# A post-LN layer with a Haar-product attention and a gated FFN: the projection moved to the Haar domain of x in groups of 512 tokens, and tokens on partitions from W_out on

**Trace summary.** The page is one execution under the profiler, slowest core; times in us unless marked ns, Lnnn a source line. Parts: engine busy times, 40 slices in busy tenths (PEclk is TensorE's granted clock), DMA queues, the critical chain, the costliest instruction groups (busy, mean ns, idle before and its releaser), DMA issues.

```text
span 781.2 us, 9313 instructions; the slowest of 8 cores (776.7 to 781.2 us)
## 1 busy us (share of the span) xinstructions
PE 711.7 (91%) x3200; PEld 316.5 (41%) x3200; DVE 310.2 (40%) x523; ACT 193.7 (25%) x295; POOL 66.3 (8%) x115
## 2 busy tenths in 40 slices
PE   1699999986778999999999999999999999999980
PEld 0244444432333444444444444444444444444430
DVE  0258868756756522122121235333412112122546
ACT  1244334241333211111111232231111111123220
POOL 2011110000000111011200101001111011000000
PEclk9799999997979999999999999999999999999985
DMA  8844435443203222222243438123332225243513
GB/s 226 272 68 81 83 60 107 113 139 83 67 1 108 80 61 75 81 81 81 67 175 122 159 125 241 55 81 110 107 95 68 81 81 189 82 162 122 175 54 107
DMA packets 34509, 84.52 MB, mean 108 GB/s; under 512 B 4768, under 2 KB 4768, under 8 KB 33440
## 3 DMA queue, kind: packets, MB, share of 16 engines
q0 software_dynamic: 21696, 60.82, 27.2%
q1 hardware_dynamic: 12768, 23.11, 9.9%
HBM read 54.56 MB, written 10.49 MB: 83 GB/s over the span
## 4 chain that ended last, share of the span: by engine, by line
PE 83%; DVE 7%; DMA 4%; issue 3%; ACT 2%; SPq 0%; DVEq 0%; ACTq 0%
PE pb L340 43%; PE pb L356 21%; PE pb L286 12%; DMA t_X<-x 4%; PE pb L256 3%; PE pb L259 2%; DVE t_ybf L444 2%; PE pb L273 1%; DVE t_ntmpb L444 1%; ACT t_etmp L407 1%; DVE t_ntmp L444 1%; DVE t_s L444 1%; DVE t_x L444 0%; DVE t_ysq L444 0%; ACT t_rr L377 0%
## 5 line engine op out<-in xcount | busy, mean ns | idle before, releaser
L340 PE MATMUL pb<-t_x,t_wgu 128*128 128x512 bf16 x1536 | 333.6, 380 | 5.8 <-DVE t_x L444 4.8
L340 PEld LDWEIGHTS pb<-t_x,t_wgu 128*128 128x128 bf16 x1536 | 150.7, 98 | 188.4 <-issue 8.6
L356 PE MATMUL pb<-t_h,t_wd 128*128 128x512 bf16 x768 | 166.4, 379 | 2.0 <-DVE t_h L444 2.0
L444 DVE TENSOR_TENSOR t_h<-pb,t_sg 128x512 bf16<-128x512 f32 x96 | 66.2, 691 | 234.0 <-PE pb L340 230.4
L420 ACT ACTIVATE t_sg<-pb 128x512 f32<-128x512 f32 x96 | 57.1, 597 | 254.1 <-PE pb L340 254.1
L356 PEld LDWEIGHTS pb<-t_h,t_wd 128*128 128x128 bf16 x768 | 75.0, 98 | 93.1 <-issue 3.0
L286 PE MATMUL pb<-t_xbf,t_wst 128*128 128x512 bf16 x448 | 96.9, 379 | 0.0
L233 POOL DMA_DIRECT2D t_wgu<-wgu x48 | 33.8, 706 | 396.6 <-PE pb L340 285.8
L286 PEld LDWEIGHTS pb<-t_xbf,t_wst 128*128 128x128 bf16 x448 | 43.8, 98 | 53.0 <-issue 0.4
L395 ACT ACTIVATE t_qv<-pb,t_bias 128x512 bf16<-128x512 f32 x64 | 42.2, 689 | 67.7 <-PE pb L286 54.1
L298 PE MATMUL pb<-t_mix,t_wo 128*128 128x512 bf16 x256 | 56.4, 379 | 0.2 <-DVE t_mix L444 0.2
(11 more groups left out here) (47 smaller groups left out, 292.2 us busy)
## 6 DMA issues: line engine op xcount, KB each, us to landing
t_wgu<-wgu POOLq DMA_DIRECT2D x48, 512.0 KB, 3.7
t_wd<-wd POOLq DMA_DIRECT2D x32, 768.0 KB, 4.5
t_wo<-wos SPq DMA_DIRECT2D x32, 256.0 KB, 3.3
t_X<-x SPq DMA_DIRECT2D x4, 1024.0 KB, 19.4
t_X<-x POOLq DMA_DIRECT2D x4, 1024.0 KB, 23.4
y<-t_y2a SPq DMA_DIRECT2D x8, 512.0 KB, 4.2
y<-t_y2b SPq DMA_DIRECT2D x8, 512.0 KB, 3.2
t_wst<-wq POOLq DMA_DIRECT2D x8, 256.0 KB, 5.9
```

Of the source, the lines that this page charges most:

```text
L340: i = e.matmul(pb[bank], wgu[n % 3][:, u * 1024 + 128 * k:u * 1024 + 128 * (k + 1)], x1[:, k * TOK + g * TG:k * TOK + (g + 1) * TG], start ...
L356: i = e.matmul(pb[n % 4], wd[n % 4][:, 128 * k:128 * (k + 1)], h[:, k * 1024 + gi * TG:k * 1024 + (gi + 1) * TG], start=(k == 0), stop=(k ...
L444: return e.tensor_tensor(out=out, in0=in0, in1=in1, op=op)
```

**Old kernel.**

- times of 3 runs: 802.02, 809.78 and 782.39 us
- profiled execution: time, span of its slowest core: 782.85 us, 781.2 us
- TensorE busy (3200 matmuls): 711.7 us, 91%
- VectorE / ScalarE / GpSimd busy: 310.2 / 193.7 / 66.3 us
- mean granted TensorE clock of that core: 0.962
- 0 to 37 us: TensorE busy, granted clock, DMA share: 14.1 us; 1.00 then 0.79; 0.81 then 0.98
- 145 to 250 us: TensorE busy: 82.8 of 105 us
- 250 to 690 us: TensorE busy: 437.0 of 440 us
- 760 to 781 us: TensorE busy: 3.0 of 21 us

**Reference program.**

```python
# x: (2, 8192, 1024); H = 16 heads, Dh = 64, M = 3 levels; v is the third part of W_qkv
qkv = x @ W_qkv.T + b_qkv;  q, v = first and last 1024 columns, split by heads
cq, cv = _haar_wavedec(q, 3), _haar_wavedec(v, 3)      # [a3, d3, d2, d1] along the tokens
# one level: d = (even - odd) / sqrt(2), a = (even + odd) / sqrt(2)
prod = [cq[j] * wq[j] * (cv[j] * wv[j]) for j in range(3)] + [cq[3] * cv[3]]
a = prod[0]
for d in prod[1:]:
    a = _haar_idwt_step(a, d)                          # inverse transform, 3 levels
x1 = layernorm(x + (a @ W_out.T + b_out))              # over the 1024 features
h  = silu(x1 @ w_gate.T / 127) * (x1 @ w_up.T / 127)   # 3072 hidden, integer weights
y  = layernorm(x1 + h @ w_down.T / 127)
```

**Patch.** Each core's tokens are ordered on the host so that in a group of 512 the Haar partners are 256, 128 and 64 columns apart. The forward transform is linear and runs along tokens, so it is applied to x (`haar`, on VectorE, fp32 in and bf16 out) in place of q and v, and the projection multiplies the transformed x, one group of 512 tokens at a time. ScalarE scales q by the level weights (`q_out`), VectorE multiplies with v from PSUM (`product`) and runs the inverse (`inverse`). wq and wv stay in SBUF for the 4 groups. W_out and down take the activations as the stationary operand, so that 128 tokens lie on partitions; LayerNorm is `bn_stats`/`bn_aggr` along the free axis and one ScalarE pass with a scale and a bias per partition, with no stats matmuls. x is loaded a second time with tokens on partitions for the residual, GpSimd adds b_out to it, and x1 is turned back to features on partitions by 8 TensorE transposes for each 128 tokens. W_out of the tiles of 128 tokens is issued between projection chunks, from the twelfth on, and between the first gate/up chunks. The two halves of the FFN and the number of gate, up, down, q, v and W_out matmuls stay (3072). All weights of a stage are resident: W_out as 2 loads, w_down as 6.

Only added and unchanged lines are shown; what they replace is in the kernel above.

```diff
--- before.py
+++ after.py
...
+            for i in range(4):
+                e.dma_start(out=xf[:, 1024 * i:1024 * (i + 1)],
+                            in_=xf_d[0][:, 1024 * i:1024 * (i + 1)]).then_inc(dma_x0[i], 16)
+            e.dma_start(out=wfeat, in_=wfeat_d).then_inc(dma_const, 16)
...
+            def load_x(g):
+                e.wait_ge(dve_haar, haar_done(g - 1, 0, 2))
+                e.dma_start(out=xf[:, 0:2048], in_=xf_d[g][:, 0:2048]).then_inc(dma_xa, 16)
+                e.wait_ge(dve_haar, haar_done(g - 1, 1, 2))
+                e.dma_start(out=xf[:, 2048:4096], in_=xf_d[g][:, 2048:4096]).then_inc(dma_xb, 16)
...
+            def add_bout(T):
+                e.wait_ge(dma_xt[T % 4], 16 * (T // 4 + 1))
+                if T == 0:
+                    e.wait_ge(dma_bout, 16)
+                e.tensor_tensor(out=yr[T % 4], in0=yr[T % 4], in1=bo, op=ALU.add).then_inc(gp_bo, 1)
...
+            def qv_mm(c, k, g, s, bank):
+                w = wv if s else wq
+                return e.matmul(pb[bank], w[:, c * D + k * 128:c * D + (k + 1) * 128],
+                                xh[g % 2][:, k * TG:(k + 1) * TG], start=(k == 0), stop=(k == 7))
+
+            def w_out(T):
+                g, t = T // 4, T % 4
+                e.wait_ge(dve_mix, 12 * (g + 1))
+                for i in range(2):
+                    if T:
+                        e.wait_ge(dve_y, 2 * T - 1 + i)
+                    for k in range(8):
+                        if T == 0 and i == 0 and k % 4 == 0:
+                            e.wait_ge(dma_wo[k // 4], 16)
+                        ins = e.matmul(pb[4 + i], mix[g % 2][:, k * TG + t * 128:k * TG + (t + 1) * 128],
+                                       wo[:, k * D + i * TG:k * D + (i + 1) * TG],
+                                       start=(k == 0), stop=(k == 7))
+                    ins.then_inc(pe_wo, 1)
...
+            def transposes(T):
+                e.wait_ge(act_x1, T + 1)
                 for c in range(NCH):
+                    ins = e.transpose(pt[T % 2][:, c * 128:(c + 1) * 128],
+                                      x1[:, T * D + c * 128:T * D + (c + 1) * 128], ident)
+                ins.then_inc(pe_tr, 1)
...
             for k in range(8):
+                e.wait_ge(dve_haar, 6 * (k // 2 + 1))
+                for c in range(2):
+                    for s in range(2):
+                        if k == 0:
+                            e.wait_ge((dma_wq, dma_wv)[s][c], 16)
+                        ins = qv_mm(c, k, 0, s, 2 * c + s)
+                        if k == 7:
+                            ins.then_inc(pe_qv, 1)
+            for m in range(2, 32):
+                g, c = m // 8, m % 8
+                if c == 0:
+                    e.wait_ge(dve_haar, haar_done(g, 1, 6))
                 for s in range(2):
+                    if g == 0:
+                        e.wait_ge((dma_wq, dma_wv)[s][c], 16)
+                    if s == 0:
+                        e.wait_ge(act_q, m - 1)
+                    else:
+                        e.wait_ge(dve_prod, m - 1)
+                    for k in range(8):
+                        ins = qv_mm(c, k, g, s, 2 * (m % 2) + s)
+                    ins.then_inc(pe_qv, 1)
+                if m >= WO_FIRST and (m - WO_FIRST) % 2 == 0:
+                    T = (m - WO_FIRST) // 2
+                    w_out(T)
+                    if T:
+                        transposes(T - 1)
+
...
+                    for c in range(HCN):
+                        if T == 0 and c % 4 == 0:
+                            e.wait_ge(dma_wd[c // 4], 16)
+                        ins = e.matmul(pb[4 + 2 * (T % 2) + i], h[:, c * 1024 + t * 128:c * 1024 + (t + 1) * 128],
+                                       wd[:, c * D + i * TG:c * D + (i + 1) * TG],
+                                       start=(c == 0), stop=(c == HCN - 1))
+                    ins.then_inc(pe_dn, 1)
...
+            for i in range(HCN):
+                gate_up(i)
+                if i < NT - NWO:
+                    w_out(NWO + i)
+                    transposes(NWO + i - 1)
+                if i == NT - NWO:
+                    transposes(NT - 1)
...
+            def q_out(m):
+                c = m % 8
+                e.wait_ge(pe_qv, 2 * m + 1)
...
+                src, dst = pb[2 * (m % 2)], qs[m % 4]
+                e.activation(out=dst[:, 0:64], in_=src[:, 0:64], func=AF.Identity,
+                             bias=abias[:, c:c + 1], scale=al3[:, c, 0:1])
+                e.activation(out=dst[:, 64:128], in_=src[:, 64:128], func=AF.Identity,
+                             bias=0.0, scale=al3[:, c, 1:2])
+                e.activation(out=dst[:, 128:256], in_=src[:, 128:256], func=AF.Identity,
+                             bias=0.0, scale=al3[:, c, 2:3])
+                e.activation(out=dst[:, 256:512], in_=src[:, 256:512], func=AF.Identity,
+                             bias=0.0, scale=C_1).then_inc(act_q, 1)
...
+            def rstd(L):
+                e.wait_ge(dve_st, 3 * L + 3)
+                e.activation(out=lnv[:, L:L + 1], in_=mv[:, 2 * L + 1:2 * L + 2], func=AF.Ln,
+                             bias=eps, scale=1.0).then_inc(act_rs, 1)
+                e.wait_ge(act_rs, 2 * L + 1)
+                e.activation(out=rs[:, L:L + 1], in_=lnv[:, L:L + 1], func=AF.Exp,
+                             bias=0.0, scale=-0.5).then_inc(act_rs, 1)
+
+            def norm(T):
+                e.wait_ge(dve_nm, T + 1)
+                e.activation(out=x1[:, T * D:(T + 1) * D], in_=yr[T % 4], func=AF.Identity,
+                             bias=nm[:, T:T + 1], scale=rs[:, T:T + 1]).then_inc(act_x1, 1)
...
+            def x1t_out(T):
+                e.wait_ge(pe_tr, T + 1)
+                e.activation(out=x1T.rearrange("p (c t) -> p c t", t=TOK)[:, :, T * 128:(T + 1) * 128],
+                             in_=pt[T % 2].rearrange("p (c t) -> p c t", t=128), func=AF.Identity,
+                             bias=0.0, scale=1.0).then_inc(act_tr, 1)
...
+            def haar(g, k0, n, done):
+
...
+                tt(t1, x3[:, :, 0:256], x3[:, :, 256:512], ALU.add).then_inc(dve_haar, 1)
+                tt(o3[:, :, 256:512], x3[:, :, 0:256], x3[:, :, 256:512], ALU.subtract).then_inc(dve_haar, 1)
+                e.wait_ge(dve_haar, done + 1)
+                tt(t2, t1[:, :, 0:128], t1[:, :, 128:256], ALU.add).then_inc(dve_haar, 1)
+                tt(o3[:, :, 128:256], t1[:, :, 0:128], t1[:, :, 128:256], ALU.subtract).then_inc(dve_haar, 1)
+                e.wait_ge(dve_haar, done + 3)
+                tt(o3[:, :, 0:64], t2[:, :, 0:64], t2[:, :, 64:128], ALU.add).then_inc(dve_haar, 1)
+                tt(o3[:, :, 64:128], t2[:, :, 0:64], t2[:, :, 64:128], ALU.subtract).then_inc(dve_haar, 1)
+
...
+            def product(m):
+                c, b = m % 8, m // 4
...
+                e.wait_ge(pe_qv, 2 * m + 2)
+                e.wait_ge(act_q, m + 1)
+                stt(dst[:, 0:64], src[:, 0:64], vbias[:, c:c + 1], qs[m % 4][:, 0:64], ALU.add, ALU.mult)
+                tt(dst[:, 64:512], src[:, 64:512], qs[m % 4][:, 64:512], ALU.mult).then_inc(dve_prod, 1)
...
+            def inverse(b):
...
+                tt(a23[:, :, 0:64], p3[:, :, 0:64], p3[:, :, 64:128], ALU.add).then_inc(dve_mix, 1)
+                tt(a23[:, :, 64:128], p3[:, :, 0:64], p3[:, :, 64:128], ALU.subtract).then_inc(dve_mix, 1)
+                e.wait_ge(dve_mix, 6 * b + 2)
+                tt(a13[:, :, 0:128], a23, p3[:, :, 128:256], ALU.add).then_inc(dve_mix, 1)
+                tt(a13[:, :, 128:256], a23, p3[:, :, 128:256], ALU.subtract).then_inc(dve_mix, 1)
+                e.wait_ge(dve_mix, 6 * b + 4)
+                if g >= 2:
+                    e.wait_ge(pe_wo, 8 * (g - 1))
+                tt(o3[:, :, 0:256], a13, p3[:, :, 256:512], ALU.add).then_inc(dve_mix, 1)
+                tt(o3[:, :, 256:512], a13, p3[:, :, 256:512], ALU.subtract).then_inc(dve_mix, 1)
...
+            def stats(L, y, i):
+
+                e.wait_ge(dve_y, 2 * L + i + 1)
+                e.bn_stats(bns[:, 12 * L + 6 * i:12 * L + 6 * i + 6], y[:, i * TG:(i + 1) * TG]).then_inc(dve_st, 1)
+                if i:
+                    e.wait_ge(dve_st, 3 * L + 2)
+                    e.bn_aggr(mv[:, 2 * L:2 * L + 2], bns[:, 12 * L:12 * L + 12]).then_inc(dve_st, 1)
+
+            def sum1(T):
+                y = yr[T % 4]
+                e.wait_ge(gp_bo, T + 1)
+                for i in range(2):
+                    e.wait_ge(pe_wo, 2 * T + i + 1)
+                    tt(y[:, i * TG:(i + 1) * TG], pb[4 + i], y[:, i * TG:(i + 1) * TG], ALU.add).then_inc(dve_y, 1)
+                    stats(T, y, i)
+
+            def sum2(T):
+                y = yr[T % 4]
+                if T < 4:
+                    e.wait_ge(act_x1, T + 13)
+                else:
+                    e.wait_ge(dma_y[T % 4], 16 * (T // 4))
+                for i in range(2):
+                    e.wait_ge(pe_dn, 2 * T + i + 1)
```

(217 more changed lines are left out.)

634 lines of the change are left out of this document (141 added, 493 removed).

**After the run.** The edit saved 7.2% of the run time.

| | before | after |
|---|---|---|
| undisturbed runs | 782.39, 783.77 us | 729.97, 724.09 us |
| undisturbed runs, measured again | 783.88 to 787.39 us (6 runs) | 724.81 to 730.76 us (4 runs) |
| ratio, first series | | 0.9284 (0.9119 to 0.9449) |
| ratio, second series | | 0.9288 (0.9250 to 0.9327) |
| profiled execution, span of the slowest core | 781.2 us | 728.4 us |

At 784 us the second ratio is a gain of 56 us. The forecast was 718 us, 703 to 745.

What follows compares the result with a forecast made beforehand. The prediction took TensorE to bound the kernel: 664 us for 3072 matmuls plus 49 us of start, waits, transposes, lower clock and tail gave 713 us, and 718 with an allowance for unseen waits; 703 to 745 us held it 8 times in 10.

Steps and rivals of the forecast that it cites:

- four losses: Kernel before: 31 us loading x, 40 us between q/v and gate beyond W_out's matmuls, 14 us FFN statistics, 28 us tail.
- a new sum of losses: Changed kernel: 14 us start, 7 before group 1, 10 transposes, 5 chunk waits, 2 turns, 4 lower clock, 7 tail; 49 us.
- The losses of the kernel before, from W_out on: Kernel before: 40 us before the first gate matmul, statistics holding TensorE four times for 14 us, 28 us after last down.
- Start: Group 0, changed kernel: about 14 us lost, reading 2.1 MB of x and 8.4 MB of weights, the last landing near 35 us.
- its 31 us: Kernel before, q/v stage ending at 141.4 us: 31 us beyond its matmuls go to loading all x before the first product.
- Before group 1: Changed kernel: 7 us, as group 1's second transform half sits behind a product and an inverse on VectorE.
- Transposes: Changed kernel, TensorE: 128 transposes cost 10 us.
- Waits for VectorE between chunks: Changed kernel: TensorE waits 5 us; VectorE carries some 33 us of work against 42 us of matmuls a group.
- Turns to down: Changed kernel, FFN: 2 us lost at the two turns to down.
- Matmuls at a lower rate near the start: Changed kernel: 4 us of lower clock near the start.
- an allowance of 5 us: Whole changed kernel: some allowance for waits not yet seen, taking the forecast from 713 to 718 us.
- The strongest way to be wrong: 32 chunks: VectorE's in-order queue costs 64 us in place of 5, lower clock 17 us; about 794 us; slower: 0.02.

**Why the prediction was right.**

The forecast was 718 us (703 to 745) and faster with a chance of 0.95; the kernel took 724 to 731 us against 782 to 787, a ratio of 0.929 (0.925 to 0.933). It split the old span into 664 us of matmuls (3072 at 0.216 us) and four losses, and put a new sum of losses beside them. Direction and size hold, and so do the losses from W_out on. At the start two mechanisms were wrong, a late first matmul and a collision, and the range was wide enough for them.

**The main cause.** TensorE bounds both kernels, and the change takes LayerNorm off its path: the 128 matmuls that summed across partitions, and TensorE's waits, in front of them and of the first gate matmul, for passes over 512 tokens x 1024 features. With tokens on partitions the chain runs over one tile of 128 tokens, on VectorE and ScalarE, behind TensorE's work on the next tiles. Two measurements show it. The statistics matmuls alone are worth 24 us: with 112 of them left out of the kernel before it took 759 us in place of 784, and 128 put back into the changed kernel cost 27 us. The layout gives the rest: with W_out put in one piece behind the projection, as in the kernel before, and b_out left out (which by itself is worth some 4 us, 0.923 against 0.929), the changed layout still took 720 to 721 us. There the stretch from the last q/v matmul to the first gate matmul was 63.0 us, against 95.7 in the kernel before and 85.9 in that kernel without its statistics matmuls. So the interleaving of W_out, which looks like the remedy for that gap, contributes nothing once the chain is short; it costs 4 us.

The 95.7 us can be taken apart: 55.3 of W_out, 22 of waits for VectorE's sums, squares and normalising passes (17 before the statistics of three groups, 4.8 before the first gate matmul), and 18 for 48 statistics matmuls, which need 10.4 at the steady rate but came behind waits, at a granted clock of 0.55 to 0.68. So each wait was paid twice, once as idle time and once as slow matmuls behind it. The 63.0 us are 55.3 of W_out, 6.3 of transposes and 1.3 of waits, at a granted clock of 1.00. No wait for the W_out weights, which went through DRAM before, stands in the old trace. What isn't separated is the size of the piece: the change makes the reduction local and also shortens the piece from 512 to 128 tokens, and no run has one without the other.

The spans can be laid side by side, each read from the chains of waits (us):

| stretch | before | before with 112 statistics matmuls less | changed, with W_out in one piece and no b_out |
|---|---|---|---|
| to the end of q/v | 141.4 | 143.4 | 147.8 |
| to the first gate matmul | 95.7 | 85.9 | 63.0 |
| to the last down matmul | 516.3 | 506.6 | 501.2 |
| tail | 27.8 | 22.8 | 6.8 |
| span | 781.2 | 758.7 | 718.8 |

Each step to the right gains outside the first row; the first row alone gets worse, so moving the Haar transform to x and the projection to groups of 512 tokens is not where the gain comes from.

**The losses of the kernel before, from W_out on.** The forecast put 40 us between q/v and gate/up, 14 us of statistics inside the FFN and 28 us of tail on the list. The FFN stretch fell by 15.1 us, of which removing the statistics matmuls alone gave 9.7. The tail is 6.8 us after the change (forecast 7): the last tile's chain is one residual sum, one bn_stats, a few short operations and a half tile of normalising, in place of statistics and 16 passes of 0.7 us. The parts within the tail and within the FFN were read from traces and not varied by themselves.

**Start.** This is the term that was wrong, in its mechanism and so in its size. The forecast had 14 us of loss in group 0, from the landing of its last weight slab near 35 us. What set it was the landing of the first two pairs of slabs, for which the steady stream of matmuls waited until 20.7 us; later slabs were never waited for, although the last landed at 43.5 us. Group 0's last matmul ended at 53.8 us, where its 128 matmuls need 27.6: 26.2 us. Of these 19.9 passed ahead of the steady stream, 2.0 in a wait for ScalarE, whose first table load (1.28 us) sat in front of the first q tile, and 4.3 went to matmuls at a lower rate: 1.7 right behind that wait, at a granted clock of 0.67, most of the rest before 25 us, where they came every 0.43 us although the trace shows a granted clock of 1.00 there. I then thought the first slabs late because sixteen shared the queues; with the later ones held back the steady stream began at 19.4 us in place of 19.6 in the mean of the eight cores, and the time did not fall (ratio 0.932 against 0.929), so that is not it. What would bring the first slabs earlier is open. The old start was also described wrongly: its 31 us were put down to loading all of x before the first product, but TensorE's first matmuls began at 15.7 us, when a part of x was there; it was the steady stream that waited, until 33.0 us. So a gain was expected up to the end of q/v, and that stretch became 6.4 us longer (147.8 us against 141.4), with b_out left out and so without the collision told next.

**Before group 1.** Forecast 7 us (a product, an inverse and half a transform on VectorE, whose parts add up to 7.6); measured 8.2 us on four of eight cores, which is the forecast's mechanism, and 14.6 us on the two slowest. The 6.4 us more were not foreseen: the forecast took VectorE's rates as if GpSimd stood still. Three bf16 operations with both inputs in SBUF took 7.25 us beside GpSimd's additions of b_out, and 0.82 us in a run without them, and with the additions left out all four runs lay between 723.8 and 725.4 us, where with them three of four lay at 730 to 731. The Trainium skill, "SBUF — State Buffer", section "SBUF: two separate sides", says that VectorE and GpSimd share a port pair that one instruction holds to its end, and that VectorE operations with two SBUF inputs are blocked only by a GpSimd operation that reads SBUF. The trace agrees: the longest of the three took 2.56 us, about one addition (2.37 us) and its own time, and a residual sum with one input in PSUM kept its 0.67 us while an addition ran (at 154.2 us). So the whole term was 14.6 on the core that set the time.

**Smaller terms.** Transposes: forecast 10 us, measured 16 tiles x 0.45 = 7.2. Waits for VectorE between chunks: forecast 5 us, measured none in the projection. The 3.3 us that stand in their place are another wait, for ScalarE's norm between gate/up chunks, where each tile makes it load two function tables of 1283 ns; that the two numbers are near each other is luck. Turns to down: 2 forecast, 2.4 measured. Matmuls at a lower rate near the start: 4 forecast, 6.6 measured, 4.3 in group 0 and 2.3 behind the wait before group 1, where the first matmuls came every 0.43 us (granted clock 0.61 from 68.4 to 74 us, the 1.2 GHz level for part of them) and the steady ones every 0.216.

The sum on the slowest core is 664 + 21.9 (start without its slow matmuls) + 14.6 + 7.2 + 3.3 + 2.4 + 6.6 + 6.8 = 726.8 us, against a span of 728.4; on a core without the collision it is 720.4, against 721.3 on core 0. The start took 8 us more than its term and the wait before group 1 took 8 us more than its own, slow matmuls 3 more; transposes and chunk waits came out 5 lower, and an allowance of 5 us on top of the forecast's 713, for waits that weren't named, took up a part. That the total came within 2% is in part luck.

**The strongest way to be wrong** was that VectorE's in-order queue would leave TensorE waiting 2 us at each of 32 chunks. From group 1 on it never did: 384 projection matmuls ran in 85.3 us with W_out behind them, and the changed kernel, with W_out spread, had no gap between 84.5 and 196 us, at a granted clock of 1.00.

**What to carry to other kernels.**

Put a reduction on the axis where it needs no other engine before you reorder work around it: here the layout closed a gap of some 30 us, and the spreading of W_out that came with it closed nothing, since the short chain already fitted behind the next tile (with the old, long chain the spreading was not tried). When GpSimd takes over an elementwise pass "for free", look at which VectorE operations with both inputs in SBUF can run at the same moment, and on all cores: a collision shows only on those where two arrivals happen to meet, and the slowest core counts. And for a start that is limited by DMA ask when the first operands land, not the last.

**What the runs showed that I had not expected.**

- A collision of GpSimd and VectorE that comes and goes: 14.6 us of wait on two cores and 8.2 us on four in one execution, and run times at two levels, 725 and 730 us, that became one level (723.8 to 725.4) without GpSimd's additions.
- Between gate/up chunks a LayerNorm tile costs ScalarE two table loads, 1283 ns each. The Trainium skill, "ScalarE: Activation LUTs", section "What ACT_TABLE_LOAD costs", gives the same 1283 ns for the load and adds about 1380 ns of drain for a switch. The load agrees; no such drain is seen around it here (an activation ended at 200.66 us, the load began at 200.67 and the next activation at 201.97 us).
- Slabs queued behind the ones that are needed hardly cost these anything (20.7 against 20.0 us on the slowest cores, 19.6 against 19.4 in the mean), while holding them back left the DMA engines at a share of 0.46 and raised the wait before group 1 to 12.7 to 15.3 us on all cores.
- A wait is paid again behind it: in the kernel before, 16 matmuls behind a wait of 7.8 us took 5.9 us (granted clock 0.60) in place of 3.5.
